# A graph network of six edge stages: 64-row windows loaded from a stored table, and two kinds of one-hots in one transfer

## The chip, the cores and the metric

The kernel runs on one core of one Trainium2 chip. The metric is the device time of one execution in microseconds (us). The profile is of one execution of the program; its times are those of that execution.

## The reference, cut to what matters

3125 nodes with 16 features, 103125 edges sorted by destination (50000 random edges in both directions, and a loop at each node). Four layers, each added to `x` after a layer normalization and a relu:

```python
def L0(X, src, dst):                       # 3 message rounds, hidden width 9
    for _ in range(3):
        msgs = mlp3_e(concat(X[dst], X[src]))
        m = segment_sum(msgs, dst, n)
        X = mlp3_x(concat(X, m))
    return X
def L1(v, e4):                             # a 16x16 matrix for each edge
    msg = einsum('ei,eio->eo', v[src], (e4 @ enet_w.T + enet_b).reshape(-1, 16, 16))
    return leaky(batchnorm(segment_sum(msg, dst, n) / count + v @ root + bias))
def L2(v, e8):
    mats = (e8 @ kernel + bias).reshape(-1, 16, 16)
    return segment_sum(einsum('eij,ej->ei', mats, v[dst]), src, n)
def L3(x):
    messages = einsum('eu,ev,uvw->ew', x[src], x[dst], W_tp)
    return zeros.at[src].add(messages) @ weight.T + bias
```

## The kernel before

Edges lie in 816 columns of 128, taken in 102 groups of 8 columns ("tiles"): 1024 edges a group. Nodes lie in SBUF as 114 rows by 28 blocks, 3192 in all. Gathers and segment sums are matmuls with one-hot matrices. Six stages follow each other, with node-wise work between them: message rounds 0, 1 and 2 (L0), then L1, L2 and L3. In each stage every engine runs its own list of steps, `skewed` over the groups: a step with lag 3 works at group i-3 while one with lag 0 works at group i. Semaphores join the engines; nothing else orders them.

**Windows.** Since edges are sorted by destination, the destinations of a pair of groups lie within a few table rows. Before each stage PE turns the node table (high and low fp16 halves, `window_table`, L876) and ACT copies it to `tab_w` (L1239). For each pair PE reads the pair's first row into a register, turns 128 table rows into a PSUM bank (`window_turns`, L801), and ACT copies them to `win` (`window_copies`, L1225). Then `window_gathers` (L822) makes for each of the group's 8 tiles two matmuls, one with the high half of the window and one with the low half, 16 a group. The scatter (`window_scatters`, L840; in L1 `product_scatters`, L857) sums a pair's messages into 128 columns of PSUM, and DVE adds them to the sums (`window_sum`, L1677), once for each pair.

**One-hots.** In round 0 DVE makes both kinds, x for the gather (L1516) and m for the scatter (L1523), ACT narrows them to fp8 (L1170, L1176), and SP stores 128 KB of each a group (`store_x` L465, `store_m` L469). Rounds 1 and 2 load both (L476, L484), L1 loads m, L2 and L3 load x.

**A round** (per group): DVE makes the one-hots of the sources (L1507); PE gathers source rows with them (L765; L748 for the few extra tiles whose results share the window's bank); POOL fetches the sources of 3 or 2 of the 8 tiles by indirect DMA (L619, with the row numbers made in L613) from a table of the round that ACT's queue has stored before (`store_table`, L1246); DVE selects (L1530, L1551) and adds what was fetched (L1560); PE turns (L936), ACT takes the relu (L1157), PE multiplies (L955), ACT reads out (L1183, L1184), PE scatters.

**L2** (per group): PE gathers windows (L822), ACT copies them (L1232), PE turns them (L936), ACT copies (L1148), PE multiplies by the edge network's matrix (L973), which leaves 9 x 16 products for each edge in PSUM; DVE multiplies 8 of the 9 by the edge's features (L1593), ACT copies the ninth (L1199), DVE adds the nine (L1596, L1641), makes one-hots of the sources (L1663; L1651, or POOL L596 for every other group), and PE scatters with them (L915). The products lie in `yw` as (tile, 9, 16), so the sum reads with a stride of 16 elements:

```python
eng.tensor_tensor(yw[:, c * per:(c + 1) * per, 0:k - 1, :], y[:, :, 0:k - 1, :],
                  e.broadcast_to([128, per, k - 1, F]), ALU.mult).then_inc(s_yr, 1)
...
eng.tensor_reduce(msg[b][:, :, :], yw[:, :, 0:k, :].rearrange("p t k o -> p t o k"), AX.X,
                  ALU.add).then_inc(s_msg, 1)
```

**L3** has the same gather and scatter, and no edge matrices. **L1** fetches 3 of 8 tiles by indirect DMA from a stored table too and has no window gather.

## Time and profile before

| | us |
|---|---|
| time, median of 3 runs | 3167.74 (3156.84 to 3175.82) |
| the profiled execution, its own time | 3167.54 |
| its span in the trace | 3165.8 |
| PE busy / DVE busy | 2557.7 (81%) / 2372.8 (75%) |
| POOL busy / ACT busy | 1641.3 (52%) / 871.8 (28%) |
| rounds 0, 1, 2 | 456.7, 400.2, 404.0 |
| L1, L2, L3 | 482.0, 650.0, 434.0 |

The stages' lengths are stretches chosen by eye from the trace, from about where a stage's first window gather begins to about where its last scatter ends. The rest of the span, about 340 us, is the preparation ahead of round 0 and the node-wise work between stages. The granted clock of the whole span is 0.91 of full.

### The profile page before, as it was taken

Reading aid. Unit: us, or ns where it says so; the run is one execution under the profiler, and the core shown is the slowest. Engines: PE = TensorE matmul, PEld = TensorE weight load, DVE = VectorE, ACT = ScalarE, POOL = GpSimd, SP = SyncE. Lnnn points to the kernel's source line nnn. Section 1 sums busy time; section 2 is a strip of 40 time slices with the busy share of each in tenths; the row PEclk is TensorE's granted clock in tenths of the full one; section 3 lists DMA queues with packets and bytes.
Section 4 is the critical chain, followed back from the end, with each engine's and each line's share of the span. In section 5 each row is a group of like instructions: output and inputs, shape, how many; then the busy total and the mean of one; then the engine's idle time right before and its main releaser. Section 6 shows DMA issues by size and latency. Waiting matters only on the chain. (4 is left out here: it accounts for less than half of the span.)

```text
span 3165.8 us, 91224 instructions
## 1 busy us (share of the span) xinstructions
PE 2557.7 (81%) x27610; PEld 2030.3 (64%) x27611; DVE 2372.8 (75%) x6524; ACT 871.8 (28%) x2665; POOL 1641.3 (52%) x1945
## 2 busy tenths in 40 slices
PE   0388878688888688886677776699999997999997
PEld 0376766577777677775666666566666665666666
DVE  3588888555555455555787887699999997999995
ACT  0266666322222122221111111122222222111111
POOL 3277777277776466773888887255555553000000
PEclk9888888689999689998999999699999998999997
DMA  6266655345544345553222322000000000111110
GB/s 78 62 168 165 166 160 160 85 103 119 123 116 96 76 106 116 119 123 71 64 69 69 71 69 59 12 22 20 22 22 22 20 22 16 32 31 30 31 31 6
DMA packets 300020, 233.63 MB, mean 74 GB/s; under 512 B 105740, under 2 KB 286892, under 8 KB 299948
## 3 DMA queue, kind: packets, MB, share of 16 engines
q1 hardware_dynamic: 251860, 225.94, 24.8%
q0 software_dynamic: 35296, 6.22, 5.3%
q10 hardware_dynamic: 12792, 0.55, 0.5%
q8 instruction: 40, 0.66, 0.1%
q14 instruction: 32, 0.26, 0.0%
HBM read 204.42 MB, written 28.11 MB: 73 GB/s over the span
## 5 line engine op out<-in xcount | busy, mean ns | idle before, releaser
L619 POOL DMA_INDIRECT g<-table_b,rows x765 | 789.2, 1032 | 204.8 <-issue 202.6
L915 PE MATMUL bank<-ohm,ohY 128*112 128x456 f16 x3264 | 670.7, 358 | 33.1 <-DVE ohY L1651 30.1
L915 PEld LDWEIGHTS bank<-ohm,ohY 128*112 128x112 f16 x3264 | 415.1, 130 | 244.1 <-DVE ohY L1651 32.4
L596 POOL TENSOR_TENSOR ohY<-parts,q7d 128x896 f16<-128x896 f16 x204 | 344.8, 1712 | 345.3 <-DVE parts L1641 345.3
L1663 DVE TENSOR_SCALAR ohm<-iota_m,m4s 128x456 f16<-128x456 f16 x1632 | 423.3, 335 | 19.0 <-PE bank L915 15.0
L765 PE MATMUL bank<-tabB,ohY 128*128 128x126 f16 x4896 | 408.0, 242 | 2.8 <-DVE ohY L1507 1.6
L765 PEld LDWEIGHTS bank<-tabB,ohY 128*128 128x128 f16 x4896 | 347.4, 105 | 40.3 <-issue 14.1
L619 POOL DMA_INDIRECT ohm<-table_h,rows x306 | 330.7, 1081 | 77.8 <-issue 75.2
L781 PE MATMUL bank<-tabH,ohY 128*128 128x224 f16 x2040 | 237.2, 277 | 129.9 <-DVE ohY L1507 120.7
L1530 DVE TENSOR_REDUCE g<-bank 128x36 f32<-128x504 f32 x306 | 206.2, 674 | 145.3 <-PE bank L765 145.3
L781 PEld LDWEIGHTS bank<-tabH,ohY 128*128 128x128 f16 x2040 | 202.3, 105 | 152.6 <-issue 128.0
L822 PE MATMUL bank<-win,ohX 128*128 128x9 f16 (+1 forms) x8160 | 283.8, 169 | 0.0
L822 PEld LDWEIGHTS bank<-win,ohX 128*128 128x128 fp8e4 (+1 forms) x8160 | 256.9, 97 | 3.1
L1157 ACT ACTIVATE tT<-bank,sc 72x128 f32<-72x128 f32 x306 | 111.1, 363 | 502.8 <-PE bank L936 488.2
L973 PE MATMUL bank<-bd_y,tT 128*128 128x288 f32 x816 | 229.7, 426 | 3.1 <-ACT tT L1148 3.0
L1596 DVE TENSOR_REDUCE msg<-yw 128x128 f32<-128x1152 f32 x102 | 216.2, 2119 | 3.5
L955 PE MATMUL bank<-bd_e,tT 73*128 73x72 f32 x612 | 144.9, 321 | 87.3 <-ACT tT L1157 80.7
L1651 DVE TENSOR_TENSOR ohY<-parts,q7d 128x896 f16<-128x896 f16 x204 | 213.2, 1089 | 0.0
L613 POOL TENSOR_TENSOR rows<-work,ones_i 128x8 int32<-128x8 int32 x204 | 58.0, 284 | 279.1 <-DMA table_b<-AB 135.7
L1215 ACT ACTIVATE ohm<-ohm,sc 128x640 f16<-128x640 f32 x102 | 84.5, 828 | 397.9 <-DVE ohm L1620 351.7
L1507 DVE TENSOR_SCALAR ohY<-bcY,pv 128x640 f16<-128x640 f16 (+1 forms) x516 | 185.2, 400 | 7.1 <-issue 3.2
L955 PEld LDWEIGHTS bank<-bd_e,tT 73*128 73x128 f32 x612 | 98.9, 203 | 131.2 <-ACT tT L1157 114.4
(259 smaller groups left out, 3819.2 us busy)
## 6 DMA issues: line engine op xcount, KB each, us to landing
ohX<-onehots_x SPq DMA_DIRECT2D x408, 128.0 KB
ohX<-onehots_m SPq DMA_DIRECT2D x306, 128.0 KB
bcX<-rel_dst SPq DMA_DIRECT2D x102, 256.0 KB
bcY<-lo_src SPq DMA_DIRECT2D x155, 142.5 KB
bcY<-lo_src SPq DMA_DIRECT2D x103, 171.0 KB
bcX<-lo_src SPq DMA_DIRECT2D x100, 142.5 KB
onehots_x<-ohX SPq DMA_DIRECT2D x102, 128.0 KB
onehots_m<-ohX SPq DMA_DIRECT2D x102, 128.0 KB
```

The costliest lines, as they stand in the source:

```text
L596: ins = eng.tensor_tensor(spread7[b][:, :, p, :, :], parts[b][:, :, p * F:(p + 1) * F].unsqueeze(2).broadcast_to([128, GT, Q7, F]), q7s[:, ...
L619: eng.indirect_dma_start(dst[slot][:, t, :], None, tab[:, :], bass.IndirectOffsetOnAxis(at[:, b, t:t + 1], 0)) \
L765: mm = eng.matmul(bank[k][:, t * HI * f:(t + 1) * HI * f], oh[1][b][:, c, at * 128:(at + 1) * 128], view[:, p, c, :, :], start=(c == 0 and ...
L781: mm = eng.matmul(to[:, (at % 2) * HI * F:(at % 2 + 1) * HI * F], oh[1][b][:, c, at * 128:(at + 1) * 128], view[:, p, c, :, :], start=(c = ...
L822: mm = eng.matmul(bank[b][:, t * f:(t + 1) * f], from_x[:, t * 128:(t + 1) * 128], win[pair[1]][:, p * f:(p + 1) * f], start=p == 0, stop= ...
L915: mm = eng.matmul(acc[p][0:Q7 * F, 0:SPAN7], spread7[b][:, t, p, :, :].rearrange("p q f -> p (q f)"), ohm[b][:, t, 0:SPAN7], start=first a ...
L955: eng.matmul(ybank[b][:, 0:k], tT[b][0:k + 1, :], bd_e[0:k + 1, :, :].rearrange("p t o -> p (t o)"), start=True, stop=True).then_inc(s_z, 1)
L973: eng.matmul(to[c % len(to)][:, 0:per * k * F], tT[b][:, :], w[:, c * per:(c + 1) * per, :].rearrange("p t o -> p (t o)"), start=True, sto ...
L1530: return eng.tensor_reduce(dst, view, AX.X, ALU.max)
L1596: eng.tensor_reduce(msg[b][:, :, :], yw[:, :, 0:k, :].rearrange("p t k o -> p t o k"), AX.X, ALU.add).then_inc(s_msg, 1)
L1651: ins = eng.tensor_tensor(spread7[b][:, :, p, :, :], parts[b][:, :, p * F:(p + 1) * F].unsqueeze(2).broadcast_to([128, GT, Q7, F]), q7s[:, ...
L1663: ins = eng.tensor_scalar(ohm[b][:, t, 0:span], iota_m[:, 0:span], m[:, bass.ds(g * GT + t, 1)], None, ALU.is_equal)
```

## The change

A group has its own window of 64 rows (`WIN` 64), so there are 102 first rows rather than 51. The window's tile has the high halves of the 64 rows on partitions 0 to 63 and the low halves on 64 to 127; the x one-hots compare the destination with the partition number modulo 64, so that one matmul a tile adds both halves (8 a group rather than 16). Windows no longer come from PE and ACT: before a stage ACT's queue stores the table of halves to DRAM (`store_windows`; in a round behind `store_table`), and SP loads each group's window with one transfer of 64 rows x 2 halves, pieces of 18 B in the rounds and 32 B in L2 and L3 (`load_w`, lag 1). `window_table`, `window_turns` and `window_copies` are gone.

Scatters have 64 moving columns, and each group has its own accumulator and its own `window_sum`. The m one-hots have 64 columns a tile. A stored row of 192 KB has x of group g and m of group g-4 side by side: one store a group in round 0 and one load a group in rounds 1 and 2, with four more at the end of each. L1 loads the m part alone, L2 and L3 the x part alone.

In L2 `yw` becomes (tile, 16, 9): the sum L1596 reads contiguously; L1593 now reads the PSUM bank with a stride of 16 elements innermost and writes runs of 8 of 9; ACT's L1199 writes with a stride of 9 elements. Every list of L2 and L3 that began with the turns has its lags less by one. In the rounds DVE reads the window's first row for each group, ahead of the round's other steps.

```diff
-    WIN = 128
+    WIN = 64
+    AHEAD_M = 4
+    XC, MC = EC // 2, EC // 4
+    oh_dram = dram("onehots", [NG + AHEAD_M, 128, XC + MC], fp16)
+    tabA_dram = dram("table_a", [WIDTH, 2 * HID], fp16)
+    tabN_dram = dram("table_n", [WIDTH, 2 * F], fp16)
...
-            def store_x(g, b, pair):
...
-            def store_m(g, b, pair):
...
+            def store_row(g, b, pair):
                 eng.wait_ge(s_x8, g + 1)
...
+                    eng.dma_start(row_of(oh_dram, g), both_xm[b]).then_inc(s_sto[b], 16)
...
+                        eng.dma_start(both_xm[k], row_of(oh_dram, g)).then_inc(s_lo8[k], 16)
...
+            def load_w(turn, xbase, tab, f):
+
+                def load_group(g, b, pair):
+                    k, start = slot_of(b, pair), first_row[0]
+                    if isinstance(g, int) and g == 0:
+                        eng.wait_ge(s_ta, (turn + 1) * 16)
+                    wait_reuse(eng, s_xg, xbase, g, 1, 4)
+                    eng.dma_start(win[k][:, 0:f],
+                                  tab[bass.ds(start, WIN), :].rearrange("r (p f) -> p r f", p=2)).then_inc(s_lw[k], 16)
+                return load_group
...
-                    skewed(eng, [(0, wide(0, 1, 1, ND0)), (0, windowed), (3, store_x), (6, store_m)])
+                    skewed(eng, [(1, read_start), (0, wide(0, 1, 1, ND0)), (0, windowed), (1, load_w(0, 0, tabA_dram, HID)),
+                                 (3, store_row)])
...
-                        skewed(eng, [(0, load_by(base, ND0)), (0, load_x(base)), (2, load_m(base))])
+                        skewed(eng, [(1, read_start), (0, load_by(base, ND0)), (0, load_rows(base)),
+                                     (1, load_w(q + 1, base, tabA_dram, HID))])
...
-            def window_turns(table_done, free, fbase, per, two_f, turned=False):
...
                     for t in range(GT):
-                        for p in range(2):
-                            mm = eng.matmul(bank[b][:, t * f:(t + 1) * f], from_x[:, t * 128:(t + 1) * 128],
-                                            win[pair[1]][:, p * f:(p + 1) * f], start=p == 0, stop=p == 1)
+                        mm = eng.matmul(bank[b][:, t * f:(t + 1) * f], from_x[:, t * 128:(t + 1) * 128],
+                                        win[k][:, 0:f], start=True, stop=True)
...
-            def window_table(k, tab, f):
...
-            def window_copies(xbase, two_f):
...
+            def store_windows(k, tab, src):
+
+                eng.wait_ge(s_tab, k + 1)
+                eng.dma_start(tab.rearrange("(j r) c -> r j c", r=ROWS),
+                              by_block(src)[0:ROWS, :, :, :].rearrange("p j k f -> p j (k f)")).then_inc(s_ta, 16)
...
                         store_table(r, tabB_dram, AB[:, :, HID:2 * HID])
-                        window_table(r, 2 * HID)
...
+                        store_windows(r, tabA_dram, tabA)
...
-                        eng.tensor_tensor(yw[:, c * per:(c + 1) * per, 0:k - 1, :], y[:, :, 0:k - 1, :],
-                                          e.broadcast_to([128, per, k - 1, F]), ALU.mult).then_inc(s_yr, 1)
+                        eng.tensor_tensor(yw[k][:, c * per:(c + 1) * per, :, 0:k - 1], y[:, :, :, 0:k - 1],
+                                          e.broadcast_to([128, per, F, k - 1]), ALU.mult).then_inc(s_yr, 1)
...
-                    eng.tensor_reduce(msg[b][:, :, :], yw[:, :, 0:k, :].rearrange("p t k o -> p t o k"), AX.X,
-                                      ALU.add).then_inc(s_msg, 1)
+                    eng.tensor_reduce(msg[b][:, :, :], yw[k], AX.X, ALU.add).then_inc(s_msg, 1)
...
             def sum_group(g, b, pair):
-                    if not b:
-                        return
...
+                    eng.tensor_tensor(to, acc[b][0:m, 0:WIN], to, ALU.add).then_inc(s_ac, 1)
```

## Rows read from the trace of the kernel before

The columns of the first group are: the stretch and its length in us; busy us (and instructions) of PE, PE's weight loads, DVE, ACT, POOL; PE's granted clock as a share of full; the mean busy share of the DMA engines; GB/s.

**Rows 1.** Busy time by stretch: round 0, round 1, L1, L2, L3

```profile
128.20:584.90 456.70, 370.58 (x5049) 316.83 (x5048) 382.05 (x1575) 296.60 (x765) 327.71 (x408) 0.84 0.60 158
623.40:1023.60 400.20, 337.36 (x5152) 292.57 (x5152) 221.60 (x659) 101.94 (x357) 279.98 (x408) 0.93 0.48 112
...
1496.00:1978.00 482.00, 354.21 (x3774) 309.82 (x3774) 376.80 (x764) 84.47 (x102) 384.29 (x459) 0.92 0.28 67
2016.00:2666.00 650.00, 620.11 (x4334) 435.53 (x4334) 603.98 (x1428) 178.28 (x765) 344.81 (x204) 0.99 0.07 21
2681.00:3115.00 434.00, 403.24 (x3416) 263.74 (x3416) 427.64 (x1122) 70.70 (x254) 0.00 (x0) 0.99 0.10 30
```

**Rows 2.** Timeline of PE over one pair of groups of L2

```profile
2298.29 3.25 PE L915 MATMUL bank<-ohm,ohY 128*112 128x456 f16 x16
...
2301.68 0.56 PE L822 MATMUL bank<-win,ohX 128*128 128x16 f16 x16
...
2304.20 3.25 PE L915 MATMUL bank<-ohm,ohY 128*112 128x456 f16 x16
...
2308.56 0.18 PE L801 MATMUL bank<-ident16b,work 32*128 32x32 f16 x1 [0.42 <-ACT gx L1232]
...
2310.72 1.13 PE L915 MATMUL bank<-ohm,ohY 128*112 128x456 f16 x5
```

**Rows 3.** DVE's groups of instructions by line and form (whole span)

```profile
L1596 DVE TENSOR_REDUCE msg<-yw 128x128 f32<-128x1152 f32 x102 | 216.2, 2119 | 3.5
...
L1593 DVE TENSOR_TENSOR yw<-bank,ea 128x256 f32<-128x256 f32 x408 | 157.9, 418 | 21.1 <-ACT yw L1199 13.1 <-issue 0.2
...
L1609 DVE TENSOR_REDUCE ohm<-bank 128x32 f32<-128x448 f32 x204 | 117.5, 617 | 6.2 <-DVE ohm L1627 4.0 <-PE bank L781 2.1 <-issue 0.2
```

**Rows 4.** One line's instructions: a sum over contiguous elements (ns min/median/max)

```profile
L1459 DVE TENSOR_REDUCE amax<-bd_y x2: 820/1082/1343, 89.7 to 90.4; 128x1 f32<-128x640 f32 x1, 128x1 f32<-128x1152 f32 x1
```

**Rows 5.** Timeline of PE over a pair of groups of round 1

```profile
1003.28 0.61 PE L840 MATMUL bank<-ohX,parts 128*19 128x128 fp8e4 x8
1003.83 1.19 PE L765 MATMUL bank<-tabB,ohY 128*128 128x126 f16 x16
...
1005.11 0.55 PE L822 MATMUL bank<-win,ohX 128*128 128x9 f16 x16
...
1009.79 0.18 PE L801 MATMUL bank<-ident16b,work 18*128 18x18 f16 x1 [0.31 <-issue]
...
1010.95 1.19 PE L765 MATMUL bank<-tabB,ohY 128*128 128x126 f16 x16
```

**Rows 6.** Timeline of POOL over the same pair, first and last of five fetches

```profile
1006.87 0.21 POOL L613 TENSOR_TENSOR rows<-work,ones_i 128x8 int32<-128x8 int32 x1 [0.83 <-DVE gs L1560]
...
1012.79 0.94 POOL L619 DMA_INDIRECT g<-table_b,rows  x1 [0.30 <-issue]
```

**Rows 7.** Waits of round 1, all engines (total us, times, longest)

```profile
POOL rows L613 <- DVE gs L1560: 26.2, 28, 1.5
```

**Rows 8.** Timeline of the start of round 1

```profile
617.74 0.27 ACTq L1246 DMA_DIRECT2D table_b<-AB  x1
...
626.82 0.21 POOL L613 TENSOR_TENSOR rows<-work,ones_i 128x8 int32<-128x8 int32 x1 [51.83 <-DMA table_b<-AB]
...
632.56 0.23 DVE L1560 TENSOR_TENSOR gs<-bank,g 128x72 f32<-128x72 f32 x1 [6.04 <-DMA g<-table_b,rows]
```

**Rows 9.** Timeline of the start of L2

```profile
2010.76 0.63 DVE L1494 SCALAR_TENSOR_TENSOR tabH<-Hn,tabH 114x448 f16<-114x448 f32 x1
...
2016.07 0.60 PE L822 MATMUL bank<-win,ohX 128*128 128x16 f16 x16
```

**Rows 10.** Timeline of round 0, one group

```profile
302.78 0.36 SPq L458 DMA_DIRECT2D bcX<-rel_dst  x1
...
306.12 0.55 PE L822 MATMUL bank<-win,ohX 128*128 128x9 f16 x16
```

**Rows 11.** DMA issues: tensor, issues, KB each, median us to landing

```profile
rel_dst<-stage SPq DMA_DIRECT2D x1, 192.0 KB, 2.3
```

More of the change, by code:

```diff
@@ L169, in gnn_program @@
         gx = [sb(f"gx{b}", [128, GT, F]) for b in range(2)]
-        half_x = [oh[0][k % 2][:, 1 - k // 2, 0:EC // 2] for k in range(4)]
-        half_m = [oh[0][k % 2][:, 1 - k // 2, EC // 2:EC] for k in range(4)]
+        both_xm = [oh[0][k % 2][:, 1 - k // 2, 0:XC + MC] for k in range(4)]
+        half_x = [v[:, 0:XC] for v in both_xm]
+        half_m = [v[:, XC:XC + MC] for v in both_xm]
         ohx8 = [v.bitcast(fp8) for v in half_x]
@@ L191, in gnn_program @@
                    .rearrange("p (t s q f) -> p t s q f", t=GT, s=2, f=F) for b in range(2)]
-        win = [sb(f"win{b}", [128, 2 * F], fp16) for b in range(2)]
+        win = [sb(f"win{k}", [128, F], fp16) for k in range(4)]
         P9 = 2 * F - 2 * HID
@@ L229, in gnn_program @@
         s_m8 = sem("onehots_m_narrowed")
-        s_stx = [sem(f"onehots_x{b}_stored") for b in range(2)]
-        s_stm = [sem(f"onehots_m{b}_stored") for b in range(2)]
+        s_sto = [sem(f"onehots{b}_stored") for b in range(2)]
+        s_lo8 = [sem(f"onehots{k}_loaded") for k in range(4)]
         s_lx = [sem(f"onehots_x{k}_loaded") for k in range(4)]
@@ L238, in gnn_program @@
         s_bad = sem("bad_made")
-        s_wt = sem("window_transposed")
-        s_wc = sem("window_copied")
+        s_lw = [sem(f"window{k}_loaded") for k in range(4)]
+        s_ta = sem("window_table_stored")
         s_xg = sem("window_gathered")
         s_ac = sem("window_sums_added")
-        s_tt = sem("table_blocks_transposed")
-        s_td = sem("table_blocks_copied")
         s_srci = sem("gather_rows_made")
@@ L357, in gnn_program, with row_by @@
         L1_BASE, L2_BASE, L3_BASE = ROUNDS * NG, (ROUNDS + 1) * NG, (ROUNDS + 2) * NG
-        LOADS_1 = LOADS_2 = ROUNDS - 1
-        LOADS_3 = LOADS_2 + 1
+        def row_by(turn, g, k):
+            return turn * ((len(range(k, NG, 4)) + 1) * 16) + (g + (4 - k)) * 4
+        LOADS_1 = ROUNDS - 1
         OM2_BASE, OM3_BASE = NG, 2 * NG
@@ L653, in _ @@
             eng.wait_ge(s_first, 1)
-            eng.matmul(bank[4][:, 0:NG // 2], ones[0:1, :], first_f[:, :], start=True, stop=True).then_inc(s_fb, 1)
+            eng.matmul(bank[4][:, 0:NG], ones[0:1, :], first_f[:, :], start=True, stop=True).then_inc(s_fb, 1)
             def turn_array(a, src):
@@ L1173, in narrow_m @@
                 eng.wait_ge(s_om, g + 1)
-                stored(s_stm, g, b)
+                stored(g + AHEAD_M, b)
                 eng.activation(nudge[:, b:b + 1], ones[0:1, 0:1], ACT.Copy)
@@ L1534, in window_start @@
             def window_start(g, b, pair):
-                if b:
-                    sum_start[0] = start_of(eng, pair)
+                sum_start[0] = start_of(eng, g)
             def rest_select9(base):
@@ L1670, in sum_group @@
                 def sum_group(g, b, pair):
-                    if not b:
-                        return
-                    if not (isinstance(g, int) and g == 1):
-                        eng.wait_ge(s_ac, base + g - 1)
+                    if not (isinstance(g, int) and g == 0):
+                        eng.wait_ge(s_ac, base + g)
                     eng.wait_ge(s_sc, base + g + 1)
                     to = sums_w[0:m, bass.ds(sum_start[0], WIN)]
-                    eng.tensor_tensor(to, acc[pair[1]][0:m, 0:WIN], to, ALU.add).then_inc(s_ac, 2)
+                    eng.tensor_tensor(to, acc[b][0:m, 0:WIN], to, ALU.add).then_inc(s_ac, 1)
                 return sum_group
```

192 lines of the change are left out of this document (91 added, 101 removed).

## The prediction

> **What bounds the kernel now.** I read the page first, for the busy shares, and then cut the span into its six stages, because the shares mix stages with different limits [rows 1]. The reader is to see three kinds. L2 is PE's: 620.1 us of PE in 650, at a clock of 0.99. DVE has 604.0 there, so it is the next limit, 5.92 us a group against L2's measured 6.2. L3 is DVE's: 427.6 of 434. L1 and the rounds belong to nobody entirely: in L1 POOL has 384.3 of 482, in round 1 PE has 337.4 of 400.2 and POOL 280.0, in round 0 DVE 382.1 and PE 370.6 of 456.7.
>
> In L2 the timeline of PE tells what a group costs [rows 2]. L915 starts at 2298.29, 2304.20 and 2310.72: 5.91 us and 6.52 us, 12.43 for a pair, 6.215 a group. PE is back to back in the first; in the second it also turns a window (L801), for which it waits 0.42 us until ACT has read the bank.
>
> In round 1 the pair takes 7.12 us of PE's time where PE doesn't wait long (L765 at 1003.83 and 1010.95) [rows 5], while the stage's mean is 400.20/51 = 7.85, or 7.59 without its start-up ((1013.73 - 626.82)/51, from POOL's first pair to the one that ends at 1012.79 + 0.94) [rows 6, 8]. POOL's five fetches with their row numbers fill 1006.87 to 1013.73 = 6.86 us of a pair with gaps that are its own issue time [rows 6], and before a pair it waits at times for DVE's `gs`: 26.2 us in 28 times over the middle 370 us [rows 7]. So a round is a loop in which PE and POOL are nearly equal, and POOL's 6.86 lies close below PE's 7.12.
>
> **The change part by part.** The sum is made against the profiled execution, 3167.5 us; the median, 3167.7, is the same, and about 0.5% (16 us) is what a measurement of this kernel can tell from no change.
>
> *L2, windows.* The turn with its wait goes: the even group loses at least the 0.61 us by which it is longer. Of the gather's 16 matmuls, 0.56 us, 8 go, at most 0.28 us; but behind the gather PE starts L973 only when ACT has copied the turn, so part of this becomes waiting. I take 0.12 a group, between 0 and 0.28. Per group 0.305 + 0.12 = 0.425, so 6.215 becomes 5.79; times 102 that is **-43 us**, between -31 (0.305 alone) and -60 (0.585).
>
> *L2, `yw`.* DVE may then not need more than 5.79. The sum L1596 takes 2119 ns for 1152 elements read with a stride of 64 B [rows 3]; the kernel's only sum over 1152 contiguous elements takes 1343 ns [rows 4]. That is -0.78 a group. L1593 multiplies 256 elements in 418 ns and will now read its bank at a stride of 64 B; L1609 reads PSUM in that same stride and takes 617 ns for 448 [rows 3], 1.4 ns an element with its fixed part against L1593's 1.6. So I take nothing for it; DVE becomes 5.92 - 0.78 = 5.14, and PE stays the limit. The other end is that L1593 pays for PSUM what L1596 pays for SBUF, (2119 - 1343)/1152 = 0.67 ns an element: 4 x 256 x 0.67 = 0.69 us a group, DVE 5.83, and L2 keeps all but 0.04 of its gain.
>
> On strides the Trainium skill, "Advanced Engine Details and Errata", section "Memory Cachelines", says that SBUF is read in lines of 16 bytes with a penalty when each access falls in another line; the two sums agree with it [rows 3, 4]. It also says that PSUM's lines have 8 bytes and that any non-contiguous pattern slows matmuls much; whether this holds for a read by VectorE it doesn't say, and L1609 doesn't show it. By the row L2 ends at 5.79 us a group; with L1593 at twice its time, as that rule could have it, at 6.81 (rival C, with a price from rows).
>
> *L2 and L3, start.* The window table now goes through DRAM. Before, 2016.07 - 2011.39 = 4.7 us pass from the ready table (2010.76 + 0.63) to the first gather [rows 9]. The nearest row for a store of such a table is L1246's, 617.74 to 626.82, 9.1 us until POOL may go [rows 8]; then a load, nearest a transfer of 192 KB with 2.3 us to land [rows 11], and 0.4 us to issue it. That is 11.8, or **+7 us** in each, **+14**. Ends: +2 (the store lands in 4.4, half) and +10 each. In L3 nothing else changes: DVE's work is the same, and PE, which loses 8 matmuls a group, wasn't the limit.
>
> *Rounds, start.* The window table is stored behind the fetch table on ACT's queue, so it lands at about 633 (between 628 if the two overlap and 636 if they add), and the first gather can come 3 us later, at 636, instead of before the first fetch, which today ends the wait at 632.56 [rows 8]. **+4** a round (0 to +7), +12 in three.
>
> *Rounds 1 and 2, loop.* PE loses half of two gathers (0.55 us each) and the turn with its wait, 0.31 + 0.12: 0.98 us of a pair at most; half of two scatters' streaming is lost too, which I leave out, since L840 also loads weights. PE's pair becomes 6.1 to 6.7 us (7.12 less 0.98, or less the 0.43 of the turn alone) [rows 5]. POOL's 6.86 is then the limit [rows 6]. The most that can be won is 7.59 - 6.86 = 0.73 x 51 = 37 us a round, the least nothing, if the waits go round a loop through `gs` that doesn't shorten. I take half, -18 each, **-36**. SP issues four transfers a group as before, one with a register to read; the window's load is issued some three groups ahead of its use and hidden by them.
>
> *Round 0, loop.* No engine is above 84%; DVE (382), PE (371), POOL (328) and transfers (0.60 busy) chase each other. It loses the same PE work; transfers become 192 KB a group instead of 256 for the one-hots. Between 0 and -28 (half a gather, 0.275 x 102); I take **-4**, since it waits for fetches. The new wait is the window's: SP can issue it near 302.8, by the other transfers of that group, and PE needs it at 306.12, 3.3 us later [rows 10], against 2.3 us for 192 KB [rows 11]. Queued behind PE's wait stand the turn, L955 and the scatter of the same group.
>
> The Trainium skill, "DMA: Bandwidth & Descriptors", section "Specifications", puts the least piece for full rate at 512 B and says that smaller ones are read, modified and written; the window's pieces are 18 and 32 B. No row of this kernel shows a load of such pieces; the price of a late one is a rival below.
>
> *L1.* POOL and the fetched rows set it; it loses no fetch. 102 additions of half the width instead of 51, 0. Prologue: two more tiny DVE operations and a longer first-row list, +0.5.
>
> **The sum.** L2 -43 + 7, L3 +7, rounds' starts +12, rounds 1 and 2 -36, round 0 -4, prologue +0.5: -56.5. From 3167.5: **3111 us**.
>
> **The rivals.**
>
> *A. The rounds don't move.* PE stops being late but the loop from POOL's fetch through `gs` back to POOL's next pair keeps 7.59. For it: round 1 has no engine above 84%. Against it: POOL's gaps inside a pair are its own. The sum loses 40: 3151 us.
>
> *B. The rounds reach POOL's 6.86* in rounds 1 and 2: another -38, 3073 us. For it: PE is the one engine near the mean, and it loses 0.98 us of 7.12.
>
> *C. L2 doesn't move,* because L1593's strided read of PSUM takes twice its 418 ns: 4 x 0.42 = +1.67, DVE 5.92 - 0.78 + 1.67 = 6.81 a group, above today's 6.215: +0.6 x 102 = +61 instead of -43, 3215 us. With half that, +0.84, DVE has 5.98 and L2 wins 24 only, 3130. The doubling is against the row of L1609.
>
> *D. Slower: the window's load comes late in round 0.* In round 0 a load issued 3.3 us ahead must land within that or PE waits. A load that lands a little late is taken up by the fetches; the loop of issue, landing, gather and release spans three groups of 4.48 us (456.7/102). Of it about 5.6 are other work (an estimate: the gather's 0.55, the one-hots and their narrowing, and five issues of SP at 0.36), so it sets the pace from 13.4 - 5.6 = 7.8 us to landing. At 10 us the group takes 5.2, +0.75 x 102 = +76, and the whole comes to 3187 us. For it: pieces of 18 B. Against it: the store of the fetch table, pieces of 36 B, 3192 of them, is through in 9.1 us [rows 8], and a window has 128.
>
> **How the numbers follow.** The forecast (3090 to 3135) 0.50; A 0.20; B 0.14; C 0.09 (half of it with the full doubling); D 0.07. The likeliest is the forecast, 3111. Faster by over 0.5% (below 3152): the forecast, B, six tenths of A, half of C, together 0.80. Within 0.5%: the rest of A and a few of D, where it is late by less, 0.10. Slower: the rest of C and D, 0.10. A range that leaves out 2 in 10 takes in the forecast, A, and most of B: 3070 to 3155.
>
> **What would show it.** L2: L915 every 5.8 us in both halves of a pair, no L801; L1596 near 1.35 us and L1593 still near 0.42 (right), or L1593 at 0.8 with PE waiting for DVE (C). Rounds 1 and 2: POOL's five fetches back to back with no wait for `gs` (B), half of them (the forecast), or L613's waits unchanged while PE idles (A). Starts: in L2 11 to 12 us from L1494's end to L822. Round 0: L822 never waiting for the window's load; if it does, with a group of over 5 us, D. The prediction is wrong most of all if the rounds, of which I only take half a gain, answer differently, or if a load of 128 small pieces holds up the one-hots behind it on SP's queue.

## The result: 0.9705 of the time before, 41 us below the forecast

The changed kernel takes 3069.6 us (median of 4 runs, 3065.03 to 3072.16) against 3162.3 before; the ratio is 0.9705, with a 95% interval of 0.9672 to 0.9739. Forecast were 3111 us in a range of 3070 to 3155: 56 us less, where 93 came, just outside the range. The profiled execution took 3071.62 us with a span of 3069.8, 96.0 less than the span before.

The same kind of stretches as [rows 1], of the changed kernel; here each goes exactly from the store of the stage's table (in L2 and L3, from the table's last instruction) to the end of the last scatter, in the order round 0, 1, 2, L1, L2, L3:

```profile
122.55:574.21 451.66, 335.34 (x4182) 284.96 (x4182) 383.39 (x1635) 248.21 (x714) 292.05 (x408) 0.82 0.61 146
607.61:1001.82 394.21, 296.17 (x4284) 255.72 (x4284) 229.02 (x717) 92.64 (x306) 281.61 (x408) 0.89 0.46 100
1035.19:1428.48 393.29, 296.13 (x4284) 254.82 (x4284) 228.98 (x717) 92.63 (x306) 281.62 (x408) 0.90 0.46 102
1456.84:1909.85 453.01, 307.06 (x3774) 273.57 (x3774) 384.44 (x819) 84.49 (x102) 353.00 (x459) 0.94 0.25 57
1943.64:2566.14 622.50, 595.56 (x3468) 409.84 (x3468) 512.55 (x1428) 191.87 (x714) 344.55 (x204) 0.98 0.09 23
2576.61:3019.72 443.11, 376.57 (x2550) 238.44 (x2550) 427.60 (x1123) 60.84 (x204) 0.00 (x0) 0.98 0.13 31
```

Cut in the same way, the kernel before has 462.1, 405.3, 409.2, 483.6, 654.5 and 438.8. "Start" is from the store to the first sum of both sides (in L2 and L3 to the first gather), "loop" the rest:

| | start before, after | loop before, after | change | forecast |
|---|---|---|---|---|
| round 0 | 16.6, 22.4 | 445.5, 429.3 | -10.4 | 0 |
| round 1 | 14.8, 24.2 | 390.5, 370.0 | -11.1 | -14 |
| round 2 | 15.1, 22.7 | 394.1, 370.6 | -15.9 | -14 |
| L1 | | 483.6, 453.0 | **-30.5** | 0 |
| L2 | 4.7, 10.2 | 649.9, 612.3 | -32.0 | -36 |
| L3 | 4.7, 10.0 | 434.1, 433.2 | +4.3 | +7 |
| all else | | 312.4, 312.0 | -0.4 | +0.5 |

So L2 and L3 came near the forecast, round 0's loop and L1 did not, and the rounds' starts cost twice the forecast. PE's work fell by 234 us in all (2557.7 to 2324.1), and the rounds show little of it.

**L2.** DVE's groups that answer to [rows 3]:

```profile
L1606 DVE TENSOR_TENSOR yw<-bank,ea 128x256 f32<-128x256 f32 x408 | 144.2, 412 | 16.5 <-ACT yw L1222 16.5
L1609 DVE TENSOR_REDUCE msg<-yw 128x128 f32<-128x1152 f32 x102 | 138.0, 1353 | 3.5
```

The sum takes 1353 ns (2119 before), and the product, which now reads its bank at a stride of 64 B, 412 ns (418). PE over a pair, as [rows 2]:

```profile
2522.64 3.25 PE L943 MATMUL bank<-ohm,ohY 128*112 128x456 f16 x16
...
2526.02 0.36 PE L862 MATMUL bank<-win,ohX 128*128 128x16 f16 x8
2526.53 2.20 PE L1001 MATMUL bank<-bd_y,tT 128*128 128x288 f32 x8 [0.16 <-ACT tT L1171]
2528.57 3.25 PE L943 MATMUL bank<-ohm,ohY 128*112 128x456 f16 x16
...
2534.42 0.94 PE L943 MATMUL bank<-ohm,ohY 128*112 128x456 f16 x4
```

5.93 and 5.85 us, where 5.91 and 6.52 stood: the longer half became as short as the other. The gather takes 0.36 us and not 0.56, but the groups are no shorter for it: L1001 follows only when ACT has copied the turn.

**Starts of rounds.** ACT's two stores, POOL's release and SP's first window load of round 1, beside [rows 8]:

```profile
607.61 0.27 ACTq L1260 DMA_DIRECT2D table_b<-AB  x1
609.17 5.32 ACTq L1253 DMA_DIRECT2D table_a<-tabA  x1
```
```profile
619.21 0.20 POOL L661 TENSOR_TENSOR rows<-work,ones_i 128x8 int32<-128x8 int32 x1 [56.10 <-DMA table_b<-AB]
```
```profile
628.07 0.56 SPq L519 DMA_DIRECT2D win<-table_a  x1
```

The fetch table is through after 11.6 us (9.1 before), the window table only after 20.5 (18.8 and 19.0 in rounds 0 and 2).

**L1.** All of POOL's fetches by line, before and then after (ns min/median/max; the second line of each is L1's):

```profile
L619 POOL DMA_INDIRECT g<-table_b,rows x765: 943/977/2572, 134.1 to 1457.6; - x192
L619 POOL DMA_INDIRECT ohm<-table_h,rows x306: 943/977/1557, 1503.0 to 1969.8; - x153
```
```profile
L667 POOL DMA_INDIRECT g<-table_b,rows x765: 940/974/1790, 133.9 to 1419.2; - x192
L667 POOL DMA_INDIRECT ohm<-table_h,rows x306: 941/947/1541, 1465.9 to 1901.5; - x153
```

The fetches are the same ones, and from L1's first fetch to its last POOL is busy or between two issues for 96 to 98% of the time in both. But 77 of the 306 took over 1.1 us before and 25 after, and their sum fell from 330.7 to 306.4 us. That stretch fell from 467.7 to 436.5 us: 24.3 us less of fetches, 7.0 less of POOL's other instructions, 9.1 less of the gaps between its issues, and 9.2 more of waiting for DVE. What lies over a long fetch shows in the timeline. Before:

```profile
1703.58 1.55 POOL L619 DMA_INDIRECT ohm<-table_h,rows  x1 [0.30 <-issue]
...
1703.64 0.67 DVE L1507 TENSOR_SCALAR ohY<-bcY,pv 128x640 f16<-128x640 f16 x2
...
1704.50 0.93 DVE L1627 SCALAR_TENSOR_TENSOR ohm<-ohm,sc 128x640 f16<-128x640 f32 x1 [0.19 <-ACT ohm L1215]
```

After:

```profile
1660.88 0.67 DVE L1521 TENSOR_SCALAR ohY<-bcY,pv 128x640 f16<-128x640 f16 x2
...
1661.07 0.23 POOL L665 TENSOR_TENSOR spare<-ones 1x1 f32<-1x1 f32 x1
...
1661.45 0.97 POOL L667 DMA_INDIRECT ohm<-table_h,rows  x1 [0.15 <-issue]
```

DVE's one-hots (and the low halves behind them) lie over the fetch in the first and beside it in the second. Over all of L1, about 56 of the 71 us of these one-hots lie over a fetch before, and 24 of 69 after; no long fetch of either kernel has neither the one-hots nor the low halves over it. The Trainium skill, "SBUF — State Buffer", section "Who interferes with whom", says that DVE's two-port modes and GpSimd exclude each other for a whole instruction. The long fetches here agree as far as 1.55 us against 0.95 goes; in rounds 1 and 2 the same one-hots lie over fetches that still take 0.95 to 1.1 us, so the rule alone doesn't tell which fetch is held up. That DVE is what stretches them is read from the overlap.

### The profile page after: what moved, and what is told of

It is laid out like the page before. It is cut to its first block, busy times and chain, and to the rows that moved or that the text cites. A ratio compares the mean times of both kernels' runs of the same rounds, so it can differ in the third digit from the quotient of the medians.

```text
span 3069.8 us, 84323 instructions
## 1 busy us (share of the span) xinstructions
PE 2324.1 (76%) x23135; PEld 1821.0 (59%) x23135; DVE 2294.6 (75%) x6730; ACT 793.4 (26%) x2390; POOL 1577.6 (51%) x1945
## 4 chain that ended last, share of the span: by engine, by line
PE 24%; DVE 18%; POOL 14%; issue 11%; DMA 9%; DVEq 3%; ACT 2%; POOLq 1%; SPq 0%; ACTq 0%
PE bank L943 10%; POOL g L667 8%; PE bank L1001 7%; DMA g<-table_b,rows 7%; DVE ohm L1675 6%; DVE ohY L1663 4%; POOL ohm L667 3%; DVE ohm L1621 2%; ACT ohm L1238 2%; DVE ohm L1632 2%; POOL spare L665 1%; DMA table_a<-tabA 1%; DVEq L336 1%; POOL rows L661 1%; DVEq L1675 1%
## 5 line engine op out<-in xcount | busy, mean ns | idle before, releaser
L667 POOL DMA_INDIRECT g<-table_b,rows x765 | 753.5, 985 | 202.4 <-issue 201.0
L813 PE MATMUL bank<-tabB,ohY 128*128 128x126 f16 x4896 | 408.0, 242 | 29.0 <-DVE ohY L1521 27.9
L667 POOL DMA_INDIRECT ohm<-table_h,rows x306 | 306.4, 1001 | 77.7 <-issue 65.7
L829 PE MATMUL bank<-tabH,ohY 128*128 128x224 f16 x2040 | 227.2, 270 | 18.4 <-DVE ohY L1521 9.6
L1001 PE MATMUL bank<-bd_y,tT 128*128 128x288 f32 x816 | 228.4, 424 | 12.9 <-ACT tT L1171 8.4
L796 PE MATMUL bank<-tabB,ohY 128*128 128x126 f16 x1836 | 189.6, 246 | 58.5 <-DMA win<-table_a 58.4
L1573 DVE TENSOR_TENSOR gs<-bank,g 128x72 f32<-128x72 f32 x306 | 71.1, 232 | 213.8 <-DMA g<-table_b,rows 200.4
L838 PE MATMUL bank<-ident16b 128*1 128x1 f16 x510 | 83.6, 164 | 179.0 <-DVE work L1687 134.1
L838 PEld LDWEIGHTS bank<-ident16b 128*1 128x1 f16 x510 | 40.4, 79 | 281.6 <-issue 190.9
L661 POOL TENSOR_TENSOR rows<-work,ones_i 128x8 int32<-128x8 int32 x204 | 46.3, 227 | 284.4 <-DMA table_b<-AB 137.1
L1521 DVE TENSOR_SCALAR ohY<-bcY,pv 128x640 f16<-128x640 f16 (+1 forms) x516 | 181.8, 392 | 11.1 <-issue 6.0
```

Of the source, the lines that this page charges most:

```text
L667: eng.indirect_dma_start(dst[slot][:, t, :], None, tab[:, :], bass.IndirectOffsetOnAxis(at[:, b, t:t + 1], 0)) \
L796: mm = eng.matmul(bank_cols, oh[1][b][:, c, at * 128:(at + 1) * 128], view[:, p, c, :, :], start=(c == 0 and p == 0), stop=(c == 1 and p = ...
L813: mm = eng.matmul(bank[k][:, t * HI * f:(t + 1) * HI * f], oh[1][b][:, c, at * 128:(at + 1) * 128], view[:, p, c, :, :], start=(c == 0 and ...
L829: mm = eng.matmul(to[:, (at % 2) * HI * F:(at % 2 + 1) * HI * F], oh[1][b][:, c, at * 128:(at + 1) * 128], view[:, p, c, :, :], start=(c = ...
L1001: eng.matmul(to[c % len(to)][:, 0:per * k * F], tT[b][:, :], w[:, c * per:(c + 1) * per, :].rearrange("p t o -> p (t o)"), start=True, sto ...
L1521: ins = eng.tensor_scalar(oh[slot][b][:, c, 0:w], src[:, 0:w], pv[:, c:c + 1], None, ALU.is_equal)
```

## The experiments

Lengths are read from the timelines as above (us); "long" counts L1's fetches over 1.1 us, by the durations as the timeline prints them. Each is one profiled execution. Where a stage isn't touched, runs of the changed kernel agree within 5 us in the rounds and L2, while the kernel before varies from 462 to 471 in round 0 and from 397 to 414 in rounds 1 and 2. The latter go with PE's mean granted clock over the round: from 396.6 us at 0.96 to 414.1 at 0.90 in the four traces that leave these rounds alone, each of the eight rounds longer where the clock is lower. In the changed kernel they don't: in the ten runs with its order on PE and its fetches they take 391 to 395 us at 0.88 to 0.94, in no order.

| run | R0 | R1 | R2 | L1 (long) | L2 |
|---|---|---|---|---|---|
| before | 462.1 | 405.3 | 409.2 | 483.6 (77) | 654.5 |
| after | 451.7 | 394.2 | 393.3 | 453.0 (25) | 622.5 |
| old products | 448.7 | 390.8 | 393.4 | 454.2 (25) | 643.8 |
| new products in before | 466.8 | 408.7 | 396.6 | 479.4 (62) | 648.8 |
| gathers twice | 452.1 | 395.0 | 394.6 | 447.5 (15) | 624.4 |
| scatters wide | 453.3 | 395.3 | 395.2 | 450.7 (19) | 621.8 |
| fixed window in before | 462.5 | 385.4 | 391.7 | 479.6 (66) | 645.8 |
| row read on PE | 452.3 | 392.0 | 395.3 | 456.8 (31) | 621.8 |
| L1 order | 450.3 | 394.3 | 393.0 | 488.9 (92) | 621.8 |
| L1 order in before | 470.7 | 407.6 | 414.1 | 489.9 (92) | 654.7 |
| L1 more load | 451.9 | 393.6 | 392.0 | 483.0 (90) | 624.7 |
| L1 half load in before | 467.9 | 404.3 | 405.7 | 484.3 (87) | 654.3 |
| wide m made | 450.7 | 392.0 | 395.2 | 451.3 (21) | 623.8 |
| store waits for m | 480.6 | 394.8 | 393.4 | 453.5 (29) | 623.9 |
| store on SP | 450.5 | 391.7 | 392.9 | 457.5 (32) | 623.5 |
| two fetches | 461.0 | 389.7 | 389.4 | 445.8 (14) | 622.3 |
| two fetches, store on SP | 459.3 | 386.6 | 384.9 | 445.3 (12) | 621.8 |
| turn first | 450.5 | 390.6 | 390.8 | 448.8 (16) | 624.1 |
| turn first, two fetches, store on SP | 457.7 | 386.1 | 384.3 | 447.9 (15) | 623.5 |
| loads on ACT | 458.2 | 351.3 | 352.5 | 446.4 (12) | 623.9 |

### L2: the layout of the products and the windows

```diff
-    yw[k] as (t o k); tensor_reduce(msg, yw)                                   # the changed kernel
+    yw[k] as (t k o); tensor_reduce(msg, yw.rearrange("p t k o -> p t o k"))
```

> The changed kernel with the products of L2 laid out as before (tile, 9, 16), so that DVE's sum reads with a stride of 64 B again. From L2's ready table to its last scatter the changed kernel takes 622.5 us, before 654.5. Theory: without the new layout DVE needs 5.92 us a group again, PE 5.84, so L2 grows by 8 to 25 us, and no more, since the windows' part of the gain stays. Rival: PE alone sets L2, then it stays within 4 us. Other rival: the layout gives nearly all of the gain, then L2 is back at 645 or more.

L2 grows by 21.3: within the theory's 8 to 25.

The opposite edit in the kernel before:

> The kernel before with the new layout of L2's products alone (tile, 16, 9). L2 takes 654.5 us from its ready table to its last scatter. Theory: PE sets L2 before the change, so a DVE that is 0.78 us a group faster gives little, 0 to 8 us; the two parts need each other (undoing the layout in the changed kernel cost 21.3). Rival: the layout gives its 21 us here too, L2 at 640 or less.

L2 falls by 5.7, as the theory has it. Alone, the layout gives 6; with the windows gone from PE, 21. The two parts of the change need each other: PE set L2's pace first, DVE next.

### Halved matmuls

```diff
-    eng.matmul(bank[...], from_x[...], win[k][:, 0:f], start=True, stop=True)
+    for p in range(2):
+        eng.matmul(bank[...], from_x[...], win[k][:, 0:f], start=True, stop=True)
```

> The changed kernel with every matmul of the window gathers issued twice into the same place, 16 a group as before. Theory, as in the prediction: behind the gather PE waits for ACT anyway, so L2 (622.5 us) grows by 0.12 x 102 = 12, at most 28; rounds 1 and 2 (394.2 and 393.3 us from the store of the table to the last scatter) are now POOL's and grow by at most 8 each. Rival: PE's matmuls are what the rounds gained from, then each of them grows by 0.25 x 102 = 25.

Nothing moves by more than 2 us in the rounds and L2. The 0.12 us a group that the forecast had for L2 (12 us) is 0.02.

```diff
-    acc[b][0:m, 0:WIN] <- to_m[:, t, :]
+    acc[b][0:m, 0:2 * WIN] <- to_m[:, u:u + 2, :]      # u = min(t, GT - 2); in L1 too
```

> The changed kernel with 128 moving columns in every scatter of the rounds and of L1 (64 more columns of one-hots, whose sums nobody reads), as wide as before. Theory that PE's time no longer counts in rounds 1 and 2: each (394.2 and 393.3 us) grows by at most 4. Rival, that the narrow scatters gave part of the rounds' 20 us: they grow by 8 or more each. L1 (453.0): if its gain came from the phase of DVE against POOL and not from PE's time, it moves only as the number of long fetches (25) does, and by under 10 us; if the narrow scatter gave it, it goes to 470 or more.

Again under 2 us, and L1 falls by 2. (The last of a group's eight tiles takes its neighbour's one-hots here, so unlike what was expected the sums that are read are not the reference's; the matmuls are as many and as wide as meant.) As the changed kernel stands, neither the halved gathers nor the narrower scatters are worth anything; what they would be worth with PE at its limit in the rounds these runs don't show.

### What the windows cost in the rounds

```diff
-    start = start_of(eng, pair)
-    eng.matmul(bank[0][:, 0:two_f], tab_w[0:two_f, bass.ds(start, WIN)], ...)
+    eng.matmul(bank[0][:, 0:two_f], tab_w[0:two_f, 0:WIN], ...)
```

> The kernel before, where PE turns the table's first 128 columns for every pair and reads no first row into a register: the gathered rows are the wrong ones, the matmuls and copies are the same in number and size. Theory that reading the register on PE was a good part of what the windows cost in the rounds: rounds 1 and 2 (405.3 and 409.2 us) fall by 10 to 20 us each, L2 (654.5) by under 6, since there PE waits for ACT. Rival, that the matmul behind ACT's copies is the cost: the rounds stay within 4 us.

Rounds 1 and 2 fall by 19.9 and 17.5, as expected, and L2 by 8.7, more than expected. PE's waits in the middle of round 1 before, and then here:

```profile
PE bank L801 <- issue: 25.8, 47, 0.8
PE bank L955 <- ACT tT L1157: 25.7, 50, 0.5
```
```profile
PE bank L954 <- ACT tT L1156: 48.1, 101, 0.6
```

The idle time ahead of the turn, in which PE reads the first row, is gone; but the wait for ACT's relu grew by nearly as much. The rest of the gain goes with the clock. Round 1 before, round 2 of the run with the new products in the kernel before, and round 1 here, in the columns of [rows 1]:

```profile
617.74:1023.04 405.30, 340.25 (x5179) 295.20 (x5179) 224.03 (x666) 104.92 (x361) 279.98 (x408) 0.92 0.48 111
1063.83:1460.38 396.55, 330.76 (x5179) 286.62 (x5179) 224.19 (x666) 104.89 (x361) 279.38 (x408) 0.96 0.50 115
619.32:1004.72 385.40, 327.01 (x5179) 285.19 (x5179) 223.43 (x666) 102.41 (x361) 279.80 (x408) 0.96 0.52 117
```

Of the 19.9 us, 13.2 are the same PE instructions taking less time (9.5 of it also in the middle row, where only the clock differs), and 6.7 are idle time. Against rounds of the kernel before at a like clock the gain is 7 to 11 us (an estimate from these rows and the spread above). The run takes away the read and the address made from it together.

```diff
+    if not b:
+        start_of(eng, g)          # PE, ahead of the window gather of the changed kernel
```

> The changed kernel with PE reading the group's first row into a register for every even group of a window stage, ahead of the gather, as before; the register isn't used. Theory that this read was what the rounds lost to the windows before: rounds 1 and 2 (394.2 and 393.3 us) grow by 8 to 20 each (less than the 18 to 20 that taking it away gave, since POOL's fetches are near the limit now), L2 (622.5) by 5 to 20, L3 by under 3. Rival, that POOL hides it: each round within 4 us.

It costs nothing there (-2 and +2), as the rival has it, and nothing in L2 either (621.8), where 5 to 20 were expected. After the change something else than PE sets the rounds' pace; that it is POOL, as the rival says, the next run tests.

### What sets the rounds after the change

First POOL, as the prediction had it:

```diff
-    ND0 = (3, 2)
+    ND0 = (2, 2)
```

> The changed kernel with 2 of 8 tiles of every group fetched by POOL, in place of 3 and 2 in turn; PE gathers the other tile with one-hots. Theory that POOL's fetches set rounds 1 and 2 after the change (7.25 us a pair, of which five fetches with their gaps are 6.86): a pair falls to about 6.5, the rounds by 25 to 45 us each, round 0 by 0 to 20. Rival, that the latency of a fetch through the sum and back sets them: they fall by under 10, or that PE, DVE or their waits for each other do, which would keep them or make them longer.

A fifth of POOL's fetches less gives 4 us a round. POOL's 6.86 us a pair was not the limit; this theory falls. Round 0 grows by 9. Then PE's wait for the relu, which had doubled from 25.7 us to this in the middle of round 1:

```profile
PE bank L983 <- ACT tT L1180: 52.4, 96, 0.6
```

```diff
-    (0, window_gathers(...)), (1, middle[0])])
+    (1, middle[0]), (0, window_gathers(...))])
```

> The changed kernel where PE, in the rounds, turns a group's sums before the next group's window gather and not behind it, so that ACT's relu runs while PE gathers. After the change PE waits 52 us a round for that relu (96 times; 26 us in 50 before), and two fetches in place of three changed a round by only 4 us. Theory that this wait took up what PE saved: it falls under 15 us a round, and rounds 1 and 2 (394.2 and 393.3 us) fall by 10 to 25 each, until POOL's fetches (6.86 us a pair, 350 a round) limit. Rival, that the sum of both sides, which waits for fetches, comes too late for the earlier turn: PE waits for it instead, and the rounds stay within 5 us or grow.

The wait goes, and the rival is right; the rounds fall by 3. In its place PE waits for DVE's sums of both sides, and these wait for fetches:

```profile
DVE gs L1573 <- DMA g<-table_b,rows: 101.1, 91, 2.7
...
PE bank L964 <- DVE gs L1573: 58.5, 68, 1.7
```

The same with `ND0 = (2, 2)` and the store below on SP:

> The same order on PE, with the windows' table on SP's queue and two fetches in every group (386.6 and 384.9 us for rounds 1 and 2 with these two alone). Theory: PE's wait for the relu falls under 10 us a round and the rounds fall by 25 to 45 each; the whole comes to 2960 to 3010. Rival, that DVE and PE wait for each other in another place: the rounds fall by under 10.

Rounds at 386.1 and 384.3, no better than with two fetches and the store on SP. But now the waits of PE and DVE name what is late: loads.

```profile
PE bank L800 <- DMA win<-table_a: 67.3, 83, 1.4
...
DVE ohY L1524 <- DMA bcX<-hi_src: 38.3, 43, 1.6
...
DVE ohY L1524 <- DMA bcY<-hi_src: 37.5, 42, 1.3
```

These loads stand on SP's queue. SP's own timeline in round 1 of the changed kernel:

```profile
862.28 0.56 SPq L519 DMA_DIRECT2D win<-table_a  x1
864.32 0.32 SPq L540 DMA_DIRECT2D bcY<-lo_src  x1
864.73 0.32 SPq L541 DMA_DIRECT2D bcY<-hi_src  x1
865.24 0.37 SPq L491 DMA_DIRECT2D ohX<-onehots  x1
865.79 0.55 SPq L519 DMA_DIRECT2D win<-table_a  x1
867.81 0.32 SPq L540 DMA_DIRECT2D bcY<-lo_src  x1
```

A group every 3.5 us: 1.47 us of it pass from the end of the window's issue to the next issue (862.84 to 864.32), in which SP reads the next first row. Before the change, where SP reads none, 0.35 us pass from one group's last issue to the next group's first:

```profile
802.98 0.36 SPq L484 DMA_DIRECT2D ohX<-onehots_m  x1
803.69 0.30 SPq L495 DMA_DIRECT2D bcY<-lo_src  x1
```

SP then waited for PE in the middle of round 1, so it was ahead of it; after the change its waits there come to 1.0 us in all. The line of the kernel before:

```profile
SPq L484 <- PE bank L840: 128.1, 84, 5.6
```

The test, with the loads of rounds 1 and 2 on ACT:

```diff
-    (1, read_start), ..., (1, load_w(q + 1, base, tabA_dram, HID))    # SP
+    (0, load_w), (4, z_parts(...)), (3, turn)                          # ACT, with start_of in load_w
```

> The kernel of the run before (the turn first, two fetches) with one move more: in rounds 1 and 2 ACT reads the first row and issues the window's load, two groups ahead, and SP only loads the other things (the windows' table is stored by ACT's queue again, which made no difference). After the change SP waits for no engine over 96 groups of a round: four issues (0.32, 0.32, 0.36 and 0.55 us, with gaps between) and 1.46 us from the last to the next group's first, in which the row is read, come to 3.54 us a group, and the rounds run at 3.6. Theory that SP's own work is what limits rounds 1 and 2 after the change: without read and window load it needs about 1.6 us a group, PE and DVE no longer wait for loaded windows and source rows (67 and 76 us in round 1), and rounds 1 and 2 (386.1 and 384.3 us) fall by 30 to 55 each, the whole to 2945 to 2995. Rival, that the transfers themselves are late (their engines, the small pieces) and not their issue: PE's and DVE's waits for them stay, and the rounds stay within 8 us. Second rival, that ACT, which reads and issues now ahead of its relu, becomes as late as SP was: PE's wait for the relu grows to over 60 us a round.

Rounds 1 and 2 fall by 34.8 and 31.8, and the granted clock, 0.94 in round 1 of both runs, is no part of it. SP waits for PE again, and no wait of PE or DVE for the loaded windows or source rows is left among the long ones:

```profile
SPq L491 <- PE bank L861: 138.1, 90, 3.0
```

This version takes 2995.3 us (2987.96 to 3000.31), 0.9458 of the kernel before (0.9418 to 0.9498) and the fastest that was run; PE is busy for 266 of 300 us in the middle of its round 1. So SP's own work set the pace with two fetches and the turn first. In the changed kernel itself SP runs at the same 3.5 us a group without waiting, but its loads were not moved there alone; and the read and the window's issue moved together, so the price of each is not separated.

### Starts of the rounds

```diff
-    store_windows(r, tabA_dram, tabA)                    # ACT
+    if g == 0: eng.wait_ge(s_tab, turn + 1); eng.dma_start(tab..., tabA...).then_inc(s_ta, 16)   # SP, load_w
```

> The changed kernel with the windows' table stored by SP's queue in the rounds, and not behind the fetch table on ACT's. From the store of the fetch table to the first sum of both sides the rounds take 22.4, 24.2 and 22.7 us (16.6, 14.8 and 15.1 before). Theory that the two stores stand behind each other on one queue: each start falls by 5 to 9 us, the whole by 15 to 27, to about 3045 to 3055. Rival, that the 6400 small pieces keep the engines of the transfers busy whichever queue they are on: each start falls by under 2 us.

Starts of 22.8, 22.1 and 22.8 us: the rival (round 1 gains 2.1, the others nothing). On two queues the window table is through 18.6 to 19.2 us after the first store, on one 18.8 to 20.5: two stores of 3192 pieces each take their time either way. The Trainium skill, "DMA: Bandwidth & Descriptors", section "Rules for kernel authors", says that spreading transfers over issuing engines gains no bandwidth and only saves issue time on a sequencer; this run agrees with the first half and the run with loads on ACT with the second.

With `ND0 = (2, 2)` as well:

> Both edits, the windows' table on SP's queue and two fetches in every group. If they don't share a cause, their gains add: the sum of what the two runs show, within 8 us.

3054.8 us, where the two runs' gains would add to 3063.7 (3069.6 + 1.8 - 7.7): 9 us better, a little beyond the expected 8. In the profiled executions about 5 of it lie in rounds 1 and 2 and 5 in L1. The cause stays open.

### Round 0

In round 0 SP waited before the change for ACT, which narrows m, with the next groups' loads queued behind; the line of its waits before, and then after:

```profile
SPq L469 <- ACT ohX L1176: 138.9, 89, 4.3
```
```profile
SPq L456 <- DVE ohY L1521: 30.1, 61, 1.1
```

```diff
-    eng.wait_ge(s_x8, g + 1)          # store_row
+    eng.wait_ge(s_m8, g - 2)
```

> The changed kernel where SP, ahead of round 0's store of a row, waits until ACT has narrowed the m one-hots of three groups earlier, as far as SP waited in the kernel before (its store of m waited 138.9 us for ACT in round 0; after the change SP waits 30 us there, for DVE). Theory: SP's loads for the next groups stood behind that wait, and that is where round 0 lost; round 0 (451.7 us, before 462.1) grows by 8 to 20. Rival, that the fewer bytes or transfers gave it: it stays within 4 us.

Round 0 grows by 28.9, more than it had gained: SP's wait for ACT does set it when it is there. That this wait is all that held up round 0 before is not shown, but PE's turns were not it: with the fixed window in the kernel before, round 0 stayed at 462.5. The other reading, POOL's fetches, which sum to 291.7 us before and 258.5 after in round 0:

```diff
-    eng.tensor_scalar(ohm[b][:, t, 0:WIN], iota_m[:, 0:WIN], ...)
+    eng.tensor_scalar(ohm[b][:, t, 0:2 * WIN], iota_m[:, 0:2 * WIN], ...)
```

> The changed kernel with DVE making 128 columns of each m one-hot tile in round 0, as before (64 of them are used). Round 0 takes 451.7 us from the store of its table to its last scatter, 462.1 before; fetches over 1.1 us sum to an excess of 45 us before and 12 after. Theory that the narrower one-hots let POOL's fetches go: the excess comes back to 30 or more and round 0 grows by 8 to 16 us. Rival, that round 0 gained from its transfers or from PE's register: it stays within 4 us.

The long fetches come back in part (75 of 255 against 39; their sum 272.1), and round 0 doesn't move (-0.9), as the rival has it: POOL has room there.

### L1

```diff
-    (0, onehots(L1_BASE, ...)), (2, product_lows(L1_BASE)), ...        # DVE
+    (2, product_lows(L1_BASE)), (0, onehots(L1_BASE, ...)), ...
```

> The changed kernel with one exchange in L1: DVE makes the source one-hots after the low halves of the products and not before them. The work and the bytes are the same, only the place of DVE's instructions against POOL's fetches moves. Theory of the overlap with the fetches: the number of fetches over 1.1 us (25 of 306) changes by more than 25, and L1 (453.0 us) moves by over 10 us the same way as their summed excess. Theory of the bytes: L1 stays within 5 us, unless the later one-hots delay PE, which would show as PE's waits for them.

With the same work and the same bytes L1 grows by 35.9 and has 92 long fetches, whose sum grows by 22.7. PE waits for the later one-hots now (111 us, where 10 were), which was expected as a possible second cause, but it isn't needed: POOL's other instructions take 14 us more, the gaps between its issues 10 more, and POOL waits 10 less for DVE, so POOL's own time makes up the whole. Half of the 92 long fetches have neither the one-hots nor the low halves over them, so these two are not all that stretches a fetch.

The same exchange in the kernel before:

> The kernel before with the exchange of the L1 order run: DVE makes the source one-hots after the low halves of the products. L1 takes 483.6 us before, with 77 of 306 fetches over 1.1 us. Theory of the overlap: in the changed kernel this order gave one-hots directly behind the low halves, over a fetch, with 92 long fetches and 488.9 us; the kernel before is already in that bad place, so L1 stays within 12 us of 483.6 and long fetches stay over 55. Rival, that this order costs L1 through PE's wait for the one-hots: L1 grows by 20 or more.

489.9 us, 92 long fetches: the kernel before was already in the bad place. The granted clock doesn't make it: it is 0.98 in this L1, 0.92 in the kernel before and 0.94 in the changed one.

```diff
-    eng.dma_start(half_m[k], row_of(ohm_dram, g))                               # before, L1
+    eng.dma_start(half_m[k][:, 0:EC // 4], row_of(ohm_dram, g)[:, 0:EC // 4])
```

> The kernel before, with L1 loading only the first half of each row of m one-hots (64 KB a group, as after the change); the scatter's one-hots of tiles 4 to 7 are left over from other groups, so their sums are not the reference's. L1 takes 483.6 us before. Theory of the bytes: L1 falls by 15 to 30 us. Theory of the overlap with the fetches: L1 stays within 8 us and keeps more than 55 long fetches.

No change: fewer bytes alone don't give L1's gain.

```diff
     eng.dma_start(half_m[k], row)                                               # after, L1
+    eng.dma_start(half_x[k], row_of(oh_dram, g)[:, 0:XC])
```

> The changed kernel with 128 KB more loaded for each group of L1 (the x one-hots, which L1 doesn't use; PE waits for them too), 192 KB a group, against 64 KB in the changed kernel and 128 KB before. L1 takes 453.0 us from the store of its table to its last scatter, 483.6 before. Theory that L1 gained by fewer bytes: L1 goes back to 475 or more. Theory that it gained because DVE's one-hots and products lie less over POOL's fetches and stretch them less (fetches over 1.1 us: 77 of 306 before, 25 after): L1 stays within 10 us of 453 and long fetches stay under 45.

This went against the theory of the overlap as I had put it: L1 is back at 483.0, with 90 long fetches, whose sum grew by 27.7. Both theories missed a part: halving the load gave nothing, more load took all. One reading is that a transfer more, for which PE waits too, shifts DVE against POOL as an exchange of order does; that is argued and not shown. Over all 20 kernels the runs with 12 to 32 long fetches have an L1 of 445 to 458, and those with 62 to 92 one of 479 to 490, and none lies between.

## Why the prediction was wrong, point by point

- **L1** is the step that failed first: "L1. POOL and the fetched rows set it; it loses no fetch". Both halves are right, and 0 was put down for it where -30.5 came; what I left out is that a fetch has no fixed price. The change touched none of POOL's instructions, but moved DVE's against them, and about 24 us are fetches that are no longer stretched; POOL's small instructions and gaps shrank with them. Without L1 the change is 65.5 us for the 56.5 forecast.
- **Rounds 1 and 2, loop**: -44 came for -36, near the size by luck, since the mechanism is another. Of the 0.98 us a pair that PE was to lose, the halved gathers were worth nothing as the changed kernel stands; the turn's stall was real, 26 us of idle time in the middle of round 1, but taking it away gave back only 7 to 11 at a like clock. "POOL's 6.86 is then the limit" was wrong: two fetches in place of three moved a round by 4. I wrote that SP issues four transfers as before, one with a register to read, and gave it no price; that was the new limit, and with two fetches and the turn first it hid 32 to 35 us a round. The register moved from PE to SP, and the stall with it.
- **Round 0**: -16 in the loop for -4. I read no waits of SP there; its store of m waited 139 us for ACT with the loads of the next groups behind it, and the common row doesn't wait for that.
- **Starts of rounds**: +23 for +12, the term of "lands at about 633": that is 15 us after the first store, and it took 18.8 to 20.5, so the first sum, which waits for the first gather now, came 6 to 9 us later and not 4.
- **L2**: -32.0 for -36, by the steps given: the even half lost its 0.6 us, DVE's sum 0.77. The row that priced the sum [rows 4] is a maximum of absolute values and not a sum; it took 1343 ns and the sum 1353, so the price held. The 0.12 us for halved matmuls was 0.02. The product's stride in PSUM cost nothing (412 ns against 418), so rival C falls, and with it, in this case, the reading of the rule on PSUM lines (the Trainium skill, "Advanced Engine Details and Errata", section "Memory Cachelines") as one for DVE's reads. **L3**: +4.3 for +7: the start grew by 5.3 and the loop fell by 0.9.
- The rivals: B's total of 3073 lies next to what came, by luck: its rounds 1 and 2 would have won 74 us in their loops, where 44 came, and L1 and round 0 made up for it. D did not come: in round 0 PE waited 2 us in all for a window. A was wrong.

Open is which part of the change moved L1's phase. The wide scatters didn't move it back; the accumulator and sum for each group were not undone alone. Nor is it shown what, beside DVE's one-hots and low halves, stretches a fetch.

## What to carry to other kernels

A queue that issues transfers is an engine: price each issue, register read and loop turn on it as instructions, and look whether it waits for anyone; one that never waits may be the limit, though no busy share shows it. Work taken from the bound engine pays only up to the next one: here PE, then SP, and in L2 PE, then DVE, where each half of the change alone gave 6 or 16 of the loop's 38 us. Compare a stage that PE paces only between runs of a like granted clock: half or more of the gain of one experiment here went with the clock. And where a stage is one engine's chain of like instructions, look at the spread of their durations, not at the mean: long ones are a sign that something else lies over them.

## What was not expected of the hardware

- Reading a row number into a register costs its engine's queue more than an issue: 1.47 us from group to group on SP, against 0.35 where SP reads none and 0.3 to 0.6 for an issue. PE stood idle for 25.8 us ahead of 47 turns of round 1, 0.55 us each, which the busy share doesn't show; how much of it counts depends on what sets the pace, and added to the changed kernel such reads cost nothing.
- An indirect fetch of 0.95 us took up to 1.55 us in L1 and 2.57 us in round 0. Wider one-hots of DVE alone raised the long ones of round 0 from 39 to 75, and another order of DVE's instructions those of L1 from 25 to 92.
- The issue of a store of 3192 pieces of 36 B stood for 5.2 to 5.3 us on ACT's queue behind another such store, and for 0.3 us on SP's; the two together took 18.8 to 20.5 us, and 18.6 to 19.2 on two queues.
